# Attention on one core: V's products issued in doubles of sixteen passes every second slot, the two kinds of transposes each moved one slot earlier

## The diff under test

Before, piece k of V's products was issued at the end of slot k+1, and slot 7 had the last two pieces. Now the pieces come in twos, at the end of slots 1, 3, 5 and 7; the even slots have none. The maxima's transposes go from the end of slot 1 to that of slot 0, and those of the weighted sums from slot 3 to slot 2. The other engines' programs stay as they were.

```diff
@@ -1966,13 +1966,12 @@
                     if i + LEAD < TWO:
                         scores(i + LEAD, slot, 0)
                     scores_T(i, slot, 1)
-                    if at >= 1 and n >= 1:
+                    if at % 2 == 1 and n >= 1:
                         sums(n - 1, at - 1)
-                    if at == PIECES - 1 and n >= 1:
                         sums(n - 1, at)
-                    if p == 0 and slot == 1 and n + 1 < NGROUPS:
+                    if p == 0 and slot == 0 and n + 1 < NGROUPS:
                         maxima(n + 1)
-                    if p == 0 and slot == 3 and n >= 2:
+                    if p == 0 and slot == 2 and n >= 2:
                         sums_T(n - 2)
```

## The program it belongs to

```python
attn = jnp.einsum('bhqd,bhkd->bhqk', q, k) * scale
attn = jax.nn.softmax(attn, axis=-1)
...
attn = attn + bias[None]
out = jnp.einsum('bhqk,bhkd->bhqd', attn, v)
out = out.transpose(0, 2, 1, 3).reshape(b, s, e)
```

## Baseline

| what | value |
|---|---|
| median of 3 runs | 2076.93 us (2070.39 to 2079.27) |
| the profiled execution: its time, its span | 2077.11 us, 2075.4 us |
| matmul instructions of V's products, `att_o_ps` | 2048 |
| TensorE busy from 1100 to 1200 us (in the attention) | 94.32 us |
| VectorE busy in the same 100 us | 90.92 us |
| ScalarE busy in the same 100 us | 82.73 us |
| GpSimd busy in the same 100 us | 24.29 us |
| granted TensorE clock in that stretch | 1.00 |

### Its profile

The page is one execution under the profiler, slowest core; times in us unless marked ns, Lnnn a source line. Parts: engine busy times, 40 slices in busy tenths (PEclk is TensorE's granted clock), DMA queues, the critical chain, the costliest instruction groups (busy, mean ns, idle before and its releaser), DMA issues. The chain is left out here.

```text
span 2075.4 us, 33422 instructions
## 1 busy us (share of the span) xinstructions
PE 1697.8 (82%) x9958; PEld 1155.9 (56%) x9959; DVE 1203.9 (58%) x1926; ACT 1086.7 (52%) x2285; POOL 614.9 (30%) x560
## 2 busy tenths in 40 slices
PE   4988898482299969899999999942599999999990
PEld 1333333282199836443444444441499999999990
DVE  6999998386611155357999999258433333333334
ACT  5777776440033324127788888612355555555554
POOL 0000000000156422211222222100377777777760
PEclk9999999755599979988999999855699999999995
DMA  3000001354022096603333333066244444444427
GB/s 127 1 0 0 0 0 41 102 185 162 9 67 64 29 308 226 132 3 71 76 96 96 96 96 91 22 219 232 72 66 73 69 68 69 68 67 69 70 22 243
DMA packets 150376, 182.07 MB, mean 88 GB/s; under 512 B 29683, under 2 KB 110974, under 8 KB 150144
## 3 DMA queue, kind: packets, MB, share of 16 engines
q1 hardware_dynamic: 108512, 136.68, 21.6%
q0 software_dynamic: 33536, 43.71, 12.3%
q10 hardware_dynamic: 8224, 0.39, 0.2%
HBM read 115.96 MB, written 70.65 MB: 90 GB/s over the span
## 5 line engine op out<-in xcount | busy, mean ns | idle before, releaser
L1284 PEld LDWEIGHTS f_ht_ps<-f_XT,f_WS 128*128 128x128 f32 x2944 | 359.9, 194 | 15.9 <-DVE f_WS L1377 2.7
L1284 PE MATMUL f_ht_ps<-f_XT,f_WS 128*128 128x128 f32 x2944 | 363.4, 277 | 3.2 <-ACT f_XT L1325 1.4
L1292 PE MATMUL f_y_ps<-W,f_HT 128*128 x1472 | 347.9, 379 | 0.0
L2099 DVE TENSOR_REDUCE att_MX<-att_s_ps 128x2 f32<-128x1024 f32 x256 | 305.8, 1217 | 68.3 <-PE att_s_ps L1856 68.1
L1248 POOL DMA_INDIRECT moe<-f_Y,TOK x184 | 278.3, 1512 | 183.1 <-ACT f_Y L1350 145.6
L2062 ACT ACTIVATE att_PT<-att_st_ps 128x512 f32<-128x512 f32 x512 | 278.8, 595 | 77.5 <-PE att_st_ps L1881 69.7
L1292 PEld LDWEIGHTS f_y_ps<-W,f_HT 128*128 128x128 f32 x1472 | 265.5, 190 | 28.6
L1377 DVE COPY f_WS<-W 128x1024 f32 x184 | 135.0, 735 | 212.0 <-issue 109.1
L303 PE MATMUL rec_gate<-rec_XC,rec_W 128*128 128x512 f32 x384 | 188.7, 645 | 68.9 <-ACT rec_R L205 42.8
L1881 PE MATMUL att_st_ps<-att_Q,att_K 50*128 50x512 f32 x512 | 223.1, 491 | 19.4 <-ACT att_PT L2062 19.0
L1385 DVE TENSOR_TENSOR f_Y<-f_y_ps,f_B 128x256 f32<-128x256 f32 x144 | 61.2, 425 | 296.4 <-PE f_y_ps L1292 296.4
(11 more groups left out here) (262 smaller groups left out, 2280.8 us busy)
## 6 DMA issues: line engine op xcount, KB each, us to landing
W<-in_w SPq DMA_DIRECT2D x48, 512.0 KB, 10.0
att_Q<-qk_pairs SPq DMA_DIRECT2D x192, 64.0 KB, 2.9
att_K<-qk_pairs SPq DMA_DIRECT2D x192, 64.0 KB, 3.0
qk_pairs<-prj_HI SPq DMA_DIRECT2D x16, 512.0 KB, 3.8
qk_pairs<-prj_LO SPq DMA_DIRECT2D x16, 512.0 KB, 5.1
rec_H<-in_xT SPq DMA_DIRECT2D x8, 512.0 KB, 7.8
recurrent_T<-rec_H SPq DMA_DIRECT2D x8, 512.0 KB, 3.3
n_YT<-recurrent_T SPq DMA_DIRECT2D x8, 512.0 KB, 3.9
```

What stands on the lines that cost most here:

```text
L1284: mm = nc.tensor.matmul(ht_ps[r % 2][:, f * P:(f + 1) * P], WS[r % 2][:, at:at + P], XT[r % 2][:, c], start=(c == 0), stop=(c == DC - 1))
L1292: mm = nc.tensor.matmul(y_ps[r % 2][:], HT[r % 2][:, f], W2[:, bass.ds(e * W_EXPERT + f * D, D)], start=(f == 0), stop=(f == FC - 1))
L2099: nc.vector.tensor_reduce(MX[n % 2][:, qc, :, p], s_ps[m % 2][:], AX.X, ALU.max).then_inc(s_mx, 1)
```

## Forecast, written ahead of the run

Three engines were taken to share the bound. Slots 4 to 7 lose 0.5 us a group, slots 0 to 3 win some back; +0.1 a group was taken, about +3 us over 32 groups, giving 2080 us, range 2056 to 2097.

## Measured

The kernel now needs 0.67% more time.

The changed kernel takes 2089.03 us (median of 6 runs, 2087.66 to 2095.07), the kernel before 2076.68 (6 runs, 2070.39 to 2079.27). The ratio is 1.0067, with a 95% interval of 1.0048 to 1.0086: slower by 0.7%, some 12 to 14 us. The spans of the two profiled executions, 2075.4 and 2088.1 us, differ by 12.7.

A forecast was written before the change was run, and what follows sets the result against it.

The forecast's parts named there:

- The step that failed: Slots 0 and 2: taking the transposes adds an estimated 0.1 to 0.3 us in all, part falling into the Exp wait.
- the sum: All eight slots: between +0.1 and +0.4 us a group; +0.1 taken, about +3 us over 32 groups.
- Slots 4 to 7: Slots 4 to 7: 5.74 us become two pairs like slots 7 and 0, 6.24 together, +0.5 us a group.
- slots 1 and 3 give back 0.28 and 0.18: Slots 1 and 3: without transposes both fall to about 1.87 us, winning 0.28 and 0.18 a group.
- The way to the other side: TensorE runs ahead; VectorE loses 0.6 of 1.0 us idle a group, about 2058 us; faster by over 0.5%: chance 0.28.

## Afterwards

### Why the prediction was right about the end, and where a step of it failed

The kernel was forecast at 2080 us, nearly unchanged and rather slower, and took 2089.03 against 2076.68. The way was right; the size came out at 12 us and not at 3, because one term was missing. The range of 2056 to 2097 is wide beside 12 us, so that the time fell into it says little. Of its chances the prediction gave 0.40 to a change within 0.5% and 0.32 to a loss of more, which is what came (0.67%).

**The step that failed** is that the moved transposes would cost 0.1 to 0.3 us a group in slots 0 and 2, partly hidden in the wait for the Exp. That price is right only where nothing holds the transposes' input: with GpSimd's addition of the residual put earlier in the kernel before and in the changed one, slot 0 went from 1.24 to 1.35 us and slot 2 from 1.35 to 1.40, 0.16 in all, and in the groups where the transposes' input is ready in time slot 0 stayed at 1.24. That input is the split of the maxima: VectorE parts the row maxima in two by a copy and a subtraction. In the change as it was made slot 0 went from 1.24 to 1.72, most of it in every fourth group, where it went to 3.03 us; slot 2 took 1.47 both times. The time at which the split is ready was in no term of the sum.

That is the main cause of the measured outcome: the split's copy over 16 columns takes 2.09 us in place of 0.18 while GpSimd adds the residual of a finished sequence, and TensorE, which since the change wants the split at the end of slot 0, stands still for 1.77 us and then, behind four of the six such copies, runs at a granted clock of 0.50 (1.2 GHz of 2.4) for 3.4 us. By the lengths of these groups the standstill costs about 1.4 us, and the lower clock, where it comes, as much again. With nothing changed but GpSimd's order, so that the addition ends before the split, those groups fell from 14.78 to 12.56 us and the ratio to the kernel before from 1.0067 to 1.0019. The same edit in the kernel before took the ratio to 0.9985 only, since there TensorE comes to the transposes some 2 us later in the group. So of the 0.67% lost, the held copies make about half by the measured times (0.34% is left between the two kernels without them), and 0.34 of 0.48 us a group by the traces. The rest is that the doubles cost more than the moved transposes give back. The held copy was to be seen in the trace of before, as a copy of 2.38 us among copies of 0.18, six in the attention; the prediction read the wait ahead of TensorE and not how late the value was on the engine that makes it.

The Trainium skill (SBUF — State Buffer, section "SBUF: two separate sides") says that GpSimd and a VectorE operation which uses both of its SBUF ports share a pair of these ports as an exclusive lock, which whoever starts first holds for its whole instruction. The trace agrees for the case that GpSimd starts first: the copy began 0.28 us after the addition and ended 0.02 us after it, and the reductions, which read PSUM, took their usual 1.22 us beside the same addition. The Trainium skill's page VectorE: DVE Perf Modes (section "The perf-mode tier table (the rule you actually need)") gives an fp32 copy within SBUF the doubled mode that reads through both ports; no run here tried a copy in another mode.

**Slots 4 to 7 were forecast at +0.5 us a group** by reading the old pair of slots 7 and 0. They took 5.82 us before and 6.17 after, +0.35: the reason held, the size was a little high. A slot without V's products lasted 1.18 us, ending in 0.45 us of waiting for the Exp, and one with sixteen passes 1.90. With the doubles alone, the transposes left in their old slots, the kernel took 2119.46 us (ratio 1.0212), so the doubles are a cost and not a saving. The forecast that slots 1 and 3 give back 0.28 and 0.18 came out at 0.17 and 0.18. In the three groups of four without a held copy the sum was +0.13 us (0.01, 0.15 and 0.24), where +0.1 was forecast for all.

**The way to the other side**, that fewer switches between the scores and V's products let TensorE run ahead and shorten VectorE's idle time, did not come: from 1000 to 1300 us that idle time was 24.6 us ahead of 189 reductions before and 34.1 ahead of 180 after. The held copies shift both figures, as VectorE counts as busy in them; with the addition out of the way in both kernels they are 32.5 ahead of 190 and 33.1 ahead of 189, so the change left the idle time as it was. What goes faster are the moves of the transposes: with single pieces and the addition out of the way the idle time was 22.8 us and the kernel took 2063.09 us (ratio 0.9937), with the doubles and the addition out of the way 2082.95 (1.0019), and the kernel before with the addition out of the way 2071.88 (0.9985). The prediction priced the moves and the doubles only together and did not see that they pull in opposite ways.

What stays open: with the addition out of the way the changed kernel's times fell into two clusters, around 2076 and 2084 us, and only one of the first was traced. Group 30, near the end of the attention, took 18.84 us before and 21.60 after, but 20.73 and 21.55 in the two kernels with the addition out of the way, which no run explains.

### What to carry to other kernels

An instruction moved to an earlier place in an in-order program wants its inputs earlier: look up when they are ready in each kind of group, the rare ones too, not only whether a wait stands ahead of the instruction today. A mean such as 752 ns for a tiny copy deserves a look at its single values; some of 2.38 us among many of 0.18 were here a collision with another engine, and reordering that engine's program took it away. Merging small pieces of work into doubles saved nothing here, where each piece filled a wait that is there anyway.

### What the runs showed of the hardware that was not expected

- A copy of 128 x 16 values from SBUF to SBUF on VectorE took 2.09 to 2.39 us while GpSimd added 128 x 1024 values in SBUF (2.35 to 2.38 us), 0.51 to 0.56 while it added 128 x 256 (0.73 us), and 0.18 otherwise. The reductions from PSUM on VectorE took their usual 1.22 us beside the larger addition.
- A standstill of TensorE of 1.77 to 1.79 us was followed by a granted clock of 0.50 for 3.4 us four times out of six in the changed kernel. In the kernel with single pieces and a held copy, standstills of 1.96 to 1.98 us were followed by it six times out of six, for 3.4 to 13.7 us, and the fourth groups from 8 to 24 took 14.94 to 18.76 us. Why it came or stayed away, and why it lasted so differently long, these runs don't show.
- Sixteen passes in one go took 0.99 us from their start to the next slot, eight 0.55 to 0.56: a double saves little over two singles (0.99 against 1.11).
